# Two pre-norm graph layers: normalised x turned in 32x32 squares by VectorE and placed by on-chip transfers

## The edit

The groups X leave ORDER (24 groups a batch become 20), and PARTS and the banks are dealt out anew. In steps 9 to 12 VectorE transposes the four 128x512 blocks of hn in 32x32 squares, each into the buffer of the block before it (the first into a new buffer, stage). In steps 13, 15, 17 and 17 the SyncE queue moves a turned block with four transfers of 32 partitions each, again into the buffer that came free. In steps 17 to 20 ScalarE and VectorE write the high and low part of hT from there. Batch 0 keeps its TensorE transposes, and so does the attention output.

```diff
@@ -40,13 +40,15 @@
 
 
 ORDER = (
-    ("L", 0, -2), ("L", 1, -2), ("K", 2, 0), ("L", 2, -2), ("Q", 2, 0), ("L", 3, -2), ("V", 2, 0), ("V", 3, 0),
-    ("K", 3, 0), ("Q", 3, 0), ("G", 0, -1), ("X", 0, 1), ("G", 1, -1), ("X", 1, 1), ("G", 2, -1), ("X", 2, 1),
-    ("X", 3, 1), ("G", 3, -1), ("K", 0, 1), ("Q", 0, 1), ("V", 0, 1), ("V", 1, 1), ("K", 1, 1), ("Q", 1, 1),
+    ("L", 0, -2), ("L", 1, -2), ("K", 2, 0), ("L", 2, -2), ("Q", 2, 0),
+    ("L", 3, -2), ("K", 3, 0), ("Q", 3, 0), ("V", 2, 0), ("V", 3, 0),
+    ("G", 0, -1), ("G", 1, -1), ("G", 2, -1), ("G", 3, -1), ("K", 0, 1),
+    ("Q", 0, 1), ("V", 0, 1), ("V", 1, 1), ("K", 1, 1), ("Q", 1, 1),
 )
-
-
-PARTS = (3, 2, 3, 3, 2, 3, 2, 3) * 4
+BANKS = (0, 1, 0, 1) + (2, 0, 1) * 5 + (2,)
+
+
+PARTS = (3, 3, 3, 2) + (3, 2) * 12 + (2, 2, 3, 2)
 
 X1_STATS = (5, 5, 6, 6)
 X1_RSTD = 7
@@ -57,6 +59,11 @@
 X_RSTD = 30
 X_APPLY = (0, 1, 2, 3)
 X_LOAD = (22, 22, 23, 23)
+X_TURN = (9, 10, 11, 12)
+X_MOVE = (13, 15, 17, 17)
+X_HI = (17, 18, 19, 20)
+X_LO = (17, 18, 19, 20)
+X_FREE = ("V", 2), ("V", 2), ("V", 3), ("V", 3)
 X_FIRST = dict(load=(0, 0, 1, 1), stats=(3, 3, 4, 4), rstd=5, apply=(6, 6, 7, 7))
 ADD_BIAS = (6, 6, 8, 10)
 ADD_BV = (15, 18, 20, 22)
@@ -72,7 +79,8 @@
                    + [("A", m, 0) for m in range(TB)] + [("V", 0, 0), ("V", 1, 0), ("K", 1, 0), ("Q", 1, 0)],
                    (0, 1, 3, 4, 0, 1, 3, 4, 3, 4, 2, 0, 1, 2)))
 AFTER = tuple(zip([("G", i, -1) for i in range(CB)] + [("L", n, -1) for n in range(TB)], (1, 2, 0, 3, 4, 1, 2, 0)))
-AFTER_HAD = ((0, ("L", 3, -2)), (1, ("L", 1, -2)), (2, ("L", 2, -2)))
+AFTER_HAD = tuple((bank, max((place, (g[0], g[1], g[2] - 1)) for place, g in enumerate(ORDER)
+                             if BANKS[place] == bank and g[2] <= 0)[1]) for bank in range(3))
 
 
 def parts(group):
@@ -97,7 +105,7 @@
             break
         for place, g in enumerate(ORDER):
             if there(g, k[1], k[2], False):
-                had[place % GROUP_BANKS] = g
+                had[BANKS[place]] = g
         had = {bank: (g[0], g[1], g[2] - 1) for bank, g in had.items()}
     return had
 
@@ -109,7 +117,7 @@
     flat = []
     for place, g in enumerate(ORDER):
         g = INSTEAD.get(g, g) if last else g
-        bank, here = place % GROUP_BANKS, there(g, first, second, last)
+        bank, here = BANKS[place], there(g, first, second, last)
         flat += [(g, bank, had[bank], c, c == parts(g)[-1]) if here else None for c in parts(g)]
         if here:
             had[bank] = g
@@ -239,6 +247,7 @@
         PTLO = sb("PTLO", [P, 4, 4, 2 * TB, 32], F32R)
         PTHI = sb("PTHI", [P, 2, 2 * TB, 4, 32], F32R)
         osum = sb("osum", [P, 2, TB, P])
+        stage = sb("stage", [P, 4, TB, 32])
         acc = sb("acc", [P, TB, DIM])
         res = sb("res", [P, TB, DIM])
         H1 = sb("H1", [P, 2, CB, TB, P], F32R)
@@ -273,6 +282,7 @@
         done = {k: sem(f"{k}_done") for k in "XAKQVGL"}
 
 
+        x_turned, x_landed = sem("x_turned"), sem("x_landed")
         dve_gate = sem("dve_gate")
 
         stats_done = [sem(f"stats_done{n}") for n in range(2)]
@@ -308,6 +318,18 @@
                 need(eng, pair_added, len(DIRECT) * b + DIRECT.index(p) + 1)
             else:
                 need(eng, att_done, DIVIDED * b + divided(p) + 1)
+
+        def turned_x(t):
+
+            return hn[:, t - 1].rearrange("p (b e) -> p b e", b=4) if t else stage[:].rearrange("p b i r -> p b (i r)")
+
+        def landed_x(t):
+
+            return turned_x(t - 1 if t else TB)
+
+        def tokens(s, t):
+
+            return hT[:, s, :, P * t:P * t + P].rearrange("p i (q r) -> p q i r", q=4)
 
         def nth(group, b):
 
@@ -347,9 +369,18 @@
 
             def load_x(b, t):
 
+                sp.wait_ge(done["X"], CB * b)
+                sp.dma_start(hn[:, t], x_rows[b, :, t]).then_inc(x_loaded[t], 16)
+
+            def move_x(b, t):
+
                 if t == 0:
-                    sp.wait_ge(psum_ready["X"], CB * b)
-                sp.dma_start(hn[:, t], x_rows[b, :, t]).then_inc(x_loaded[t], 16)
+                    sp.wait_ge(x_turned, TB * b)
+                else:
+                    sp.wait_ge(x_landed, 64 * (TB * (b - 1) + t))
+                for q in range(4):
+                    sp.dma_start(landed_x(t)[:, q],
+                                 turned_x(t)[32 * q:32 * q + 32]).then_inc(x_landed, 16)
 
             def exchange(b, k):
 
@@ -377,6 +408,9 @@
                             load_x(b + 1, t)
                         if X_LOAD[t] == n and not nearly and not last:
                             load_x(b + 2, t)
+                    for t in range(TB):
+                        if X_MOVE[t] == n and not last:
+                            move_x(b + 1, t)
                     if n in STORE and not first and not second:
                         store_row(b - 2, STORE[n])
                     if n in LAST_STORE and last:
@@ -421,16 +455,14 @@
                 kind, i, db = group
                 psum = (group_bank + o_bank)[bank]
 
-                if (kind, i) == ("K", 0):
-                    pe.wait_ge(done["X"], CB * (b + db) + c + 1)
-                elif (kind, i) == ("G", 0):
+                if (kind, i) == ("G", 0):
                     pe.wait_ge(h1_done, TB * (b + db) + c + 1)
                 elif (kind, i) == ("L", 0):
                     pe.wait_ge(done["G"], CB * (b + db) + c + 1)
                 if not c:
                     if before is not None:
                         pe.wait_ge(done[before[0]], nth(before, b))
-                    if kind in "KQV" and (kind, i) != ("K", 0):
+                    if kind in "KQV":
                         pe.wait_ge(done["X"], CB * (b + db + 1))
                     elif kind == "X":
                         pe.wait_ge(normed[0], TB * (b + db + 1))
@@ -623,6 +655,12 @@
                 nc.scalar.activation(rows[:, t], rows[:, t], ACT.Relu, bias=ln[n]["var"][:, t:t + 1],
                                      scale=ln[n]["rstd"][:, t:t + 1]).then_inc(normed[n], 1)
 
+            def x_hi_part(b, t):
+
+                act.wait_ge(x_landed, 64 * (TB * (b - 1) + t + 1))
+                act.wait_ge(psum_ready[X_FREE[t][0]], TB * (b - 1) + X_FREE[t][1] + 1)
+                nc.scalar.copy(tokens(HI, t), landed_x(t).rearrange("p q (i r) -> p q i r", r=32)).then_inc(hi_ready["X"], 1)
+
             def h1_hi_part(b, t):
 
                 act.wait_ge(normed[1], TB * b + t + 1)
@@ -649,6 +687,8 @@
                                 h1_hi_part(b - 1, t)
                             if not last and (X_FIRST["apply"] if first else X_APPLY)[t] == n:
                                 ln_apply(0, b + 1, hn, t)
+                            if not last and X_HI[t] == n:
+                                x_hi_part(b + 1, t)
                         if h + 1 < HEADS:
                             exponent(b, h + 1, q)
                         elif not last:
@@ -807,6 +847,22 @@
                 else:
                     normalise_out(b, p)
 
+            def turn_x(b, t):
+
+                dve.wait_ge(normed[0], TB * b + t + 1)
+                nc.vector.sem_inc(dve_gate, 1)
+                if t == 0:
+                    dve.wait_ge(done["X"], CB * b)
+                else:
+                    dve.wait_ge(x_turned, TB * (b - 1) + t)
+                nc.vector.transpose(turned_x(t).rearrange("p b (i r) -> p b i r", r=32), hn[:, t].rearrange("p (i c b) -> p b i c", i=CB, b=4)).then_inc(x_turned, 1)
+
+            def x_lo_part(b, t):
+
+                dve.wait_ge(hi_ready["X"], TB * b + t + 1)
+                nc.vector.tensor_tensor(tokens(LO, t), landed_x(t).rearrange("p q (i r) -> p q i r", r=32), tokens(HI, t).bitcast(F32),
+                                        ALU.subtract).then_inc(done["X"], 1)
+
             def ln_stats(n, b, src, t):
                 nc.vector.bn_stats(ln[n]["stats"][:, t], src[:, t]).then_inc(stats_done[n], 1)
 
@@ -845,6 +901,12 @@
                         done_pair = joined(b, n, first)
                         if done_pair:
                             join(*done_pair)
+                        for t in range(TB):
+                            if X_TURN[t] == n and not last:
+                                turn_x(b + 1, t)
+                        for t in range(TB):
+                            if X_LO[t] == n and not last:
+                                x_lo_part(b + 1, t)
                         if not first:
                             ln_x1(b - 1, n)
                         if first:
```

## The program it belongs to

```python
h = relu(layernorm(x))
q, k, v = h @ Wq + bq, h @ Wk + bk, h @ Wv + bv        # 8 heads of 64
scores = q k^T / sqrt(64) + where(adj == 0, -1e9, 0)
x = x + softmax(scores) @ v
h = relu(layernorm(x))
x = x + (adj * deg^-0.5 * deg^-0.5) @ (h @ W1) + b1
```

## Baseline

| | |
|---|---|
| time, median of 3 runs | 2964.53 us (2964.19 to 2964.74) |
| profiled execution: its own time | 2961.07 us |
| profiled execution: span | 2959.3 us |
| TensorE (PE) busy | 2888.1 us, 98% |
| VectorE (DVE) busy | 2546.2 us, 86% |
| ScalarE (ACT) busy | 2225.9 us, 75% |
| GpSimd (POOL) busy | 1909.1 us, 65% |
| DMA packets, share of 16 engines | 59.5%, 442.15 MB |
| chain that ended last | PE 92%, DVE 2%, all others 1% or less |
| exchange transfer (PTLO<-blocks), issue to landing | 2.7 us median, 2048 of them |
| granted TensorE clock | 0.99 of full speed |

### Profiler output for the unedited kernel

How to read it: one execution, slowest core, us unless ns; L and a number is a source line. 1 busy time by engine, 2 the same in 40 slices (tenths; PEclk the granted TensorE clock), 3 DMA queues, 4 the chain that set the end, 5 groups by cost and what they waited for, 6 DMA issues and landing times.

```text
span 2959.3 us, 58948 instructions
## 1 busy us (share of the span) xinstructions
PE 2888.1 (98%) x16400; PEld 2505.3 (85%) x16400; DVE 2546.2 (86%) x5490; ACT 2225.9 (75%) x4113; POOL 1909.1 (65%) x1127
## 2 busy tenths in 40 slices
PE   5899999999999999999999999999999999999996
PEld 4788888888888888888888888888888888888885
DVE  6888888888888888888888888888888888888883
ACT  4777777777777787778777778777777777777772
POOL 1566666776666676666676667666667666666763
PEclk8999999999999999999999999999999999999998
DMA  5565655665656666556666556656566656566652
GB/s 164 136 150 143 161 145 151 153 164 142 154 148 155 152 159 153 147 146 157 158 147 160 146 145 163 156 143 164 142 153 154 163 143 157 147 150 153 152 145 64
DMA packets 374716, 442.68 MB, mean 150 GB/s; under 512 B 44176, under 2 KB 306320, under 8 KB 374672
## 3 DMA queue, kind: packets, MB, share of 16 engines
q1 hardware_dynamic: 374672, 442.15, 59.5%
HBM read 72.88 MB, written 33.55 MB: 36 GB/s over the span
## 4 chain that ended last, share of the span: by engine, by line
PE 92%; DVE 2%; issue 1%; DMA 1%; SPq 1%; ACT 1%; POOL 1%; DVEq 0%; ACTq 0%; POOLq 0%
PE group_bank L415 57%; PE score_bank L471 15%; PE o_bank L495 15%; PE o_bank L505 2%; PE group_bank L459 2%; SPq L361 1%; DVE blocks L768 1%; DVE score_bank L758 1%; DMA PTLO<-blocks 0%; DMA KS<-KS 0%; POOL PTLO L986 0%; SPq L352 0%; DVE KS L735 0%; PE o_bank L415 0%; DVE stats L811 0%
## 5 line engine op out<-in xcount | busy, mean ns | idle before, releaser
L986 POOL TENSOR_TENSOR PTLO<-PTLO,PTHI 128x1024 fp32r<-128x1024 f32 x512 | 1232.4, 2407 | 764.7 <-ACT PTHI L605 763.9
L598 ACT ACTIVATE score_bank<-score_bank,nmin 128x512 f32<-128x512 f32 x1024 | 678.5, 663 | 421.5 <-DVE nmin L758 409.3
L758 DVE CUSTOM_DVE_ANT_0 score_bank<-score_bank,mask 128x512 f32<-128x512 f32 x1024 | 711.1, 695 | 239.3 <-PE score_bank L471 225.7
L768 DVE STREAM_TRANSPOSE blocks<-score_bank 128x512 f32<-128x512 f32 x1024 | 728.3, 711 | 63.5 <-ACT score_bank L598 58.3
L471 PE MATMUL score_bank<-KS,QS 128*128 128x512 f32 x2048 | 658.1, 403 | 29.8 <-DVE blocks L768 16.0
L605 ACT CAST PTHI<-PTLO 128x1024 fp32r<-128x1024 f32 x512 | 537.0, 1049 | 16.5 <-DMA PTLO<-blocks 9.6
L495 PE MATMUL o_bank<-PTHI,VS 128*128 128x256 f32 x2048 | 540.4, 286 | 6.5 <-POOL PTLO L986 6.4
L495 PE MATMUL o_bank<-PTLO,VS 128*128 128x256 f32 x2048 | 531.6, 281 | 0.0
L495 PEld LDWEIGHTS o_bank<-PTHI,VS 128*128 128x128 f32 x2048 | 388.0, 189 | 42.7 <-POOL PTLO L986 6.3
L495 PEld LDWEIGHTS o_bank<-PTLO,VS 128*128 128x128 f32 x2048 | 386.9, 189 | 31.8
L415 PE MATMUL group_bank<-AT,H 128*128 128x512 f32 x1524 | 400.7, 399 | 13.1 <-POOL H L980 13.0
(11 more groups left out here) (73 smaller groups left out, 3430.4 us busy)
## 6 DMA issues: line engine op xcount, KB each, us to landing
PTLO<-blocks SPq DMA_DIRECT2D x2048, 128.0 KB, 2.7
KS<-KS SPq DMA_DIRECT2D x256, 256.0 KB, 4.1
hn<-in_x_dram SPq DMA_DIRECT2D x128, 256.0 KB, 3.9
acc<-in_x_dram SPq DMA_DIRECT2D x128, 256.0 KB, 2.8
out_dram<-res SPq DMA_DIRECT2D x128, 256.0 KB, 2.6
blocks<-in_L_gnn_Wk_dram SPq DMA_DIRECT2D x1, 1024.0 KB, 8.2
res<-in_L_gnn_Wq_dram SPq DMA_DIRECT2D x1, 1024.0 KB, 10.8
acc<-in_adj_dram SPq DMA_DIRECT2D x1, 1024.0 KB, 10.6
```

The source lines that it names most:

```text
L598: nc.scalar.activation(scores[:], scores[:], ACT.Exp, scale=-1.0, bias=nmin[:, h, i:i + 1], accum_out=sums[:, h, i:i + 1]).then_inc(exp_do ...
L758: nc.vector.tensor_tensor_reduce(scores[:], scores[:], mask[:, i], 1.0, 3.4e38, ALU.add, ALU.min, nmin[:, h, i:i + 1]).then_inc(masked, 1)
L768: nc.vector.transpose(to[:, :, :, i % 2], score_bank[score_place(m)][:].rearrange("p (j c b) -> p b j c", j=TB, b=4)).then_inc(turned, 1)
L986: nc.gpsimd.tensor_tensor(PTLO[:, k % 4], PTLO[:, k % 4].bitcast(F32), PTHI[:, k % 2].rearrange("p m q r -> p q m r").bitcast(F32), ALU.su ...
```

## Expected

TensorE was taken as the bound, busy for 98% of the span. From 2964.5 us, 54 us of transposes came off and 12 us for the late exchange and VectorE went on: 2922 us, range 2904 to 2968.

## Timing with the edit

Slower: a run takes 5.2% more time than it did.

The change makes the kernel slower: 3117.9 us median (3116.56 to 3121.19, 4 runs) against 2964.4 us for the kernel before on the same chip, a ratio of 1.0521 (95% interval 1.0503 to 1.0540). That is about 155 us, or 5 us for each of the 31 batches whose x is turned the new way. The profiled execution has a span of 3115.3 us.

What follows compares the result with a forecast made beforehand.

Steps and rivals of the forecast that it cites:

- the charge of 0.4 us a batch: TensorE's added waiting for the late exchange and the fuller VectorE together: 0.4 us a batch, 12 us in all.
- TensorE's saving: Sixteen TensorE transposes of x removed per batch, 0.11 us each, 1.76 us a batch for 31 batches: 54 us saved.
- The two copies after the transposes keep their number and size, only with SBUF as source: Copies writing hT's high and low parts: same number and size, source now SBUF, no time charged for that.
- The price of the turns: Four added VectorE transposes a batch, about 0.71 us each like the score turn: 2.8 us a batch, 88 us in all.
- VectorE's room: VectorE goes from 2546 to about 2634 us, 91% busy, still under TensorE; a little more waiting for score banks.
- The queue: SyncE's last two moves at step 17 hold it 7.7 us; next exchange some 4.5 us late once a batch, mostly slack.
- The strongest way to the other side: Late exchange and fuller VectorE starve TensorE over 2.5 us a batch, exceeding 1.76 us saved: about 2988 us; slower, chance 0.11.

## Afterwards

### Why the prediction was wrong

The prediction was 2922 us, 42 us faster than before; the kernel takes 3118 us, 155 us slower. The saving on TensorE came as forecast. The step that failed is the charge of 0.4 us a batch for all that the new work makes TensorE wait: it was 6.7 us. Main cause: the SyncE queue and VectorE, which took over the transposes, now deliver weights, score banks and hT after TensorE needs them. The queue's sixteen added transfers alone hold an exchange of weights back by 7.5 us; without them the kernel took 3049.6 us, 68 us less. With the pieces put in one after another, the time went like this:

| | us | added |
|---|---|---|
| kernel before | 2963 | |
| TensorE transposes out, groups dealt as before, turns cut to 32 columns, no transfers, one-input stand-ins for the subtractions | 2909 | -54 |
| with the subtractions that read both inputs from SBUF | 2971 | +62 |
| with the new deal of the groups | 2998 | +27 |
| with the full turns | 3050 | +52 |
| with the on-chip transfers: the full change | 3118 | +68 |

The run at 2971 us spread over 2961 to 2978 us, so its two steps are less sure than the others. In the run at 2909 us the new waits of K 0 and of the loads of x are in, and they cost nothing there. The sizes hold for this order. With the transfers in, the full turns add 19 us and not 52, and without the full turns the transfers add 101 us. In the full change the two-input subtractions and the new deal are worth nothing (3118.6 and 3114.6 us with one of them taken out), because TensorE then waits for the late exchanges instead. So the transfers are the largest single cost, 68 to 101 us, and none of the four pieces alone explains the loss.

**TensorE's saving: right.** The prediction put sixteen transposes at 0.11 us each, 54 us in all. With nearly everything that came in their place taken out, the kernel took 2909.0 us against 2962.2 us, 53 us less, and TensorE's busy time fell from 2888.1 to 2834.3 us.

**"The two copies after the transposes keep their number and size, only with SBUF as source": this step failed.** It put the change of source at nothing. Number and size are the same, the time is not. The subtraction took 0.67 us with one input in PSUM, and 1.27 to 1.56 us mean, by the run, with both in SBUF. The timeline of the full change shows why (DVE is VectorE, POOL is GpSimd):

```profile
1523.50 1.75 POOL L1029 TENSOR_TENSOR acc<-acc,osum 128x512 f32<-128x512 f32 x1
...
1525.19 2.41 POOL L1048 TENSOR_TENSOR PTLO<-PTLO,PTHI 128x1024 fp32r<-128x1024 f32 x1
1525.25 2.90 DVE L863 TENSOR_TENSOR hT<-stage,hT 128x512 fp32r<-128x512 f32 x1
...
1527.55 1.75 POOL L1021 TENSOR_TENSOR acc<-acc,bv_rows 128x512 f32<-128x512 f32 x1
```

The subtraction begins 0.06 us after GpSimd's and ends 0.55 us after it: it stood still for GpSimd's whole instruction. GpSimd's next one was held in turn, 1.75 us where it takes 1.29 us undisturbed. So it was throughout the trace: of the 124 subtractions, the 34 that did not begin inside a GpSimd instruction took 0.69 us each, and the 90 that did ended 0.55 to 0.69 us after it, however long it still had to run. The Trainium skill has this rule on the page SBUF — State Buffer, section Who interferes with whom: a VectorE instruction with two SBUF inputs contends with a GpSimd instruction that reads SBUF, and one of them waits fully. The trace agrees, with 2.90 us against 0.69 us for one that met no GpSimd work. As GpSimd works for 62% of the span, an overlap is the rule. This is a cost where VectorE has no room: replaced by stand-ins with one input (bn_stats of the same block), the subtractions gave back 62 us in the kernel without turns and transfers (groups dealt as before), and nothing in the full change.

**The price of the turns: too low.** The prediction took 0.71 us from the turn of the score block, whose source is PSUM. The turn of x with its source in SBUF took 1.10 us. With turns and subtractions VectorE's busy time grew by 2732.1 - 2546.2 = 186 us, where 88 us were forecast. With the transfers left out, the full turns made the kernel 52 us slower than turns of 32 columns (3049.6 against 2997.8 us), mostly by a wait at step 19 (about 1.0 of the 1.7 us a batch) for low weights that GpSimd made late. The prediction also read VectorE's room too kindly from TensorE's side: of the 29.8 us that TensorE idled before score products, 16.0 us were for banks that VectorE had to turn, and that says nothing of how near VectorE was to making it wait.

**The queue: mechanism right, size wrong.** The prediction said that the last two moves hold the queue for 7.7 us and send one exchange a batch off 4.5 us late, but that most of it lies in slack, and charged 0.4 us a batch for this and for VectorE together. The two moves took 6.53 us to issue, the wait for landing included, less than forecast. But the queue was behind before they began: another move, two K copies and an exchange stood just ahead of them. So three exchanges a batch were late, by 2.5, 7.5 and 2.1 us on average, and of the 3 us of idle time an exchange that was set against the moves, the recorded waits give 2.1 us (1008.5 us over 476 waits). The slack did not cover 7.5 us. TensorE waited 1.6 us at step 22 for the last moved block of hT and 1.0 us at step 23 for weights of the late exchange; without the transfers these two steps took 3.29 and 2.32 us, against 4.64 and 3.36 us with them. How much of this is the issuing itself and how much the wait for landing between moves, no run separates. By the table, what was charged at 0.4 us is (3118 - 2909) / 31 = 6.7 us a batch, of which the transfers are 2.2, VectorE's turns and subtractions 3.7 and the new deal of the groups 0.9.

**What was not considered: the new deal of the groups.** It gives steps 5 to 13 two parts less than before. A chain runs there from VectorE's statistics of x1 through GpSimd's reciprocal root to the low part of the weights, and it had 0.3 us to spare before. TensorE waits 1.07 us at step 9, in part for that low part and in part for a score bank that VectorE turns late behind the statistics, and 1.22 us at step 13 for GpSimd's low part. It does so in every run with the new deal, whether turns and transfers are in or not; with the groups dealt as before these waits are gone. In the kernel without turns and transfers that is worth 27 us. The rest of the 71 us that was expected of it came up again as a wait at step 27, for a K copy behind a VectorE that was busy for 29.3 of 30 us.

**The strongest way to the other side** was named rightly, a late exchange and a fuller VectorE that starve TensorE, but at 2.5 us a batch and a chance of 0.11. The wait was 6.7 us a batch, 0.9 us of it by the new deal, which that rival did not contain.

### What to carry to other kernels

- A TensorE at 98% says only that it ends last. Before moving work off it, look in the stretch concerned at how far the other engines' results lie ahead of their use: here one was made 0.3 us before it was needed, and VectorE's mean load of 86% hid a stretch of 30 us in which it was busy for 26.4 us, and the longer subtractions and short turns alone filled it to 29.3 us.
- A duration is carried over only between instructions with the same operands in the same memories. With one operand moved from PSUM to SBUF, so that both lay in SBUF, a VectorE subtraction took 0.69 us instead of 0.67 us alone, and 1.27 to 1.56 us on average beside a busy GpSimd.
- A queue of transfers is an engine with an order. Count its issue time and its waits ahead of every transfer that TensorE needs, over several steps and not only for the last two moves, and try each piece of a change alone: two that cost 68 and 52 us one after the other hid two more that showed nothing while those were in.

### What the runs showed of the hardware

- A VectorE subtraction of 128x512 with both inputs in SBUF took 0.69 us alone and 2.90 us when it began 0.06 us after a GpSimd instruction of 2.41 us; GpSimd instructions of 1.29 us took 1.75 us when they met one.
- A VectorE transpose of 128x512 fp32 in 32x32 squares, reading every fourth element, took 0.71 us from PSUM and 1.08 to 1.10 us from SBUF. All 124 of the latter lay between 1.04 and 1.13 us, so it was not GpSimd that lengthened them. No run here turned a 512-column SBUF block with contiguous reads, so what part the stride has in it is open. The Trainium skill, page SBUF — State Buffer, section Door 1: The DMA port swizzle, says of SBUF that accesses that go to a new 16-byte line each time pay for it; every read here does, and whether that makes the 0.39 us no run here shows.
- A transfer of 64 KB within SBUF landed after 2.1 us and one of 128 KB after 2.7 us, while the queue needed 0.6 us to issue either: a transfer of half the size held the queue for as long.
